# Thirty-two expert tiles planned from the counts of twelve batches and begun inside the last attention batch; the other 47 planned, and the padding rows written, during tiles

## The chip, the cores and the metric

The kernel runs on one core of one Trainium2 chip. The metric is the device time of one execution in microseconds: 578.91 us, the median of 3 runs (578.73 to 579.76).

## What is computed

Sixteen batches of 128 tokens with 256 features go through attention (with a low-rank adapter ahead of it), a second conditioned matmul, a router that picks the best 4 of 16 experts for each token, and those experts.

```python
x = x + attn(cond(x, W, A[idx], Bm[idx], scalings[idx]), Wq, bq, Wk, bk, Wv, bv, Wo, bo)   # 16 heads, causal
h = x @ W2[id] + b2[id]
logits = h @ router_weight.T + router_bias
top_val, top_idx = top_k(logits, 4);  score = softmax(top_val)
gate_up = h @ gate_up_proj[e] + gate_up_proj_bias[e]
gate = min(gate_up[..., ::2], 7);  up = clip(gate_up[..., 1::2], -7, 7)
out = ((up + 1) * gate * sigmoid(1.702 * gate)) @ down_proj[e] + down_proj_bias[e]
x = x + sum over the token's 4 experts of score * out
```

## The kernel before

The program has two stages. In the **attention stage** every engine runs `step(i)` once for each batch, and three batches overlap in a step: `proj` is the projection of batch i+1, `attn` the attention of batch i, `tail` the output projection, second matmul and router of batch i-1. The order of the pieces in a step is written out by hand for each engine. At the end of a batch VectorE chooses the four experts (`choose`), adds the batch to the running counts (`ranked`), and works out rows and gates (`place`). GpSimd then scatters the batch's rows to `x_sorted` in DRAM with four indirect DMAs (`scatter`), where each expert has 17 tiles of 128 rows.

In the **tile stage** `NT = 79` tiles of 128 rows run. A tile is loaded by SyncE into one of `RING = 8` slots (`load`), transposed on TensorE (`xt`), multiplied with the expert's gate and up weights (`gate_up`), biased and clipped on VectorE, sent through the sigmoid on ScalarE and the two products on VectorE, transposed again (`ht`), multiplied with the down weights (`down`), scaled on VectorE, and added by GpSimd to `out` and `more_rows` in turn with an accumulating indirect DMA (`add`). On TensorE, step t holds `xt(t+1)`, `down(t-3)`, `ht(t-2)`, `gate_up(t)`. The load of tile t+8 waits until the add of tile t has landed, since it takes its slot.

Between the stages stands a serial stretch. After the last batch's `place`, TensorE makes the total counts; VectorE turns them in 12 dependent steps into a table of each tile's expert and position (the plan); SyncE and ScalarE write 8 padding tiles each behind the experts' rows (`pad_behind`, line 265); TensorE puts the plan on one row, VectorE copies it, and SyncE waits for plan, scatters and pads before `load(0)` (line 350). TensorE fills part of that stretch with matmuls whose result nobody reads (`keep_busy`, line 428; `linger` puts some between the pieces of the last batches):

```python
def linger(i, first=0, drain=0, last=0):
    if isinstance(i, int):
        keep_busy({-1: first, B - 1: drain, B: last}.get(i, 0), onesb, causal)
```

Lines that the steps below touch: 386 and 393 (GpSimd's masked keys and scatters), 415 (adds), 444 to 470 (tail pieces on TensorE), 645 `xt`, 652 `gate_up`, 660 `ht`, 667 `down`, 753 (exponentials of the gates on ScalarE), 756 (a first sigmoid, which brings its table), 996 (VectorE takes `gate_up`'s bank), 239 (an engine reads the plan into registers).

## Time and profile before

| | us |
|---|---|
| median of 3 runs | 578.91 |
| the profiled execution | 577.89 |
| its span, first to last instruction | 576.1 |
| attention stage, to the end of the step of batch 15 | about 278 |
| from there to the first tile's transposes | about 27 |
| tile stage on TensorE, 79 tiles | about 243 |
| last adds, sum of `out` and `more_rows` | about 27 |

The rows of the next section but one come from this profiled execution. Times count from the first instruction. A matmul's end is modelled; the time between starts is the safer reading. "idle before <-releaser" tells how long an engine had nothing to do before a group, and what ended it. The clock in a window is TensorE's granted clock as a share of full speed: 1.00 is 2.4 GHz, 0.50 is 1.2 GHz.

### The profile page before, as it was taken

What the parts mean: (1) busy time and instruction counts of PE and PEld (TensorE: products, weight loads), DVE (VectorE), ACT (ScalarE), POOL (GpSimd) and SP (SyncE); (2) the same over time, 40 slices, a digit from 0 to 9 for tenths busy, and PEclk for the clock granted to TensorE, in tenths of its full rate; (3) what the DMA queues carried; (4) which work ended last, traced back from release to release, by engine and by line L of the source; (5) the groups of instructions that cost most, each with busy time, mean ns of one, the idle gap of its engine ahead of it and who ended that gap; (6) DMA issues with size and microseconds to landing.
All of it is one profiled execution on the core that took longest, in us unless ns stands there. A gap on an engine that the chain in (4) does not pass through costs nothing.

```text
span 576.1 us, 11761 instructions
## 1 busy us (share of the span) xinstructions
PE 533.1 (93%) x2832; PEld 343.7 (60%) x2833; DVE 412.2 (72%) x1122; ACT 251.7 (44%) x817; POOL 261.8 (45%) x196
## 2 busy tenths in 40 slices
PE   9999999999999999999967999999999999999910
PEld 4676666776666677666523666666666666666500
DVE  0667877777787777788523888888878888788812
ACT  2665565566556556656202333333333333333300
POOL 2321555444455544445530555555455455554530
PEclk9999999999999999999987999999999999999965
DMA  6923554344555434445262355455545554555359
GB/s 209 324 76 130 179 179 140 109 152 136 177 178 169 138 114 150 140 166 166 70 215 78 67 96 88 82 93 93 85 89 90 94 93 81 91 94 94 55 137 330
DMA packets 55160, 75.52 MB, mean 131 GB/s; under 512 B 8530, under 2 KB 45906, under 8 KB 54866
## 3 DMA queue, kind: packets, MB, share of 16 engines
q1 hardware_dynamic: 40434, 54.84, 30.9%
q0 software_dynamic: 14448, 19.31, 18.3%
q10 hardware_dynamic: 256, 1.12, 0.6%
q8 instruction: 9, 0.15, 0.1%
q14 instruction: 13, 0.11, 0.1%
HBM read 49.39 MB, written 28.23 MB: 135 GB/s over the span
## 4 chain that ended last, share of the span: by engine, by line
PE 87%; DMA 4%; DVE 3%; issue 2%; SPq 1%; ACTq 1%; ACT 1%; POOL 0%; DVEq 0%; POOLq 0%
PE bank L652 24%; PE bank L667 11%; PE bank L519 9%; PE bank L536 6%; PE bank L503 6%; PE bank L526 5%; PE bank L496 4%; PE bank L645 3%; PE bank L660 3%; PE bank L444 3%; PE bank L458 2%; PE bank L428 2%; PE bank L497 2%; PE bank L510 2%; DMA We<-more_rows 1%
## 5 line engine op out<-in xcount | busy, mean ns | idle before, releaser
L652 PE MATMUL bank<-We,PT 128*128 x316 | 150.3, 598 | 0.0
L386 POOL TENSOR_TENSOR kM<-kT,small 128x1024 f32<-128x1024 f32 x32 | 60.1, 1898 | 130.1 <-ACT kT L717 130.1
L704 ACT ACTIVATE P<-P,nmax 128x128 f32<-128x128 f32 x256 | 92.1, 393 | 46.6 <-DVE nmax L803 46.5
L996 DVE TENSOR_TENSOR P<-bank,be 128x512 f32<-128x512 f32 x79 | 54.5, 690 | 46.2 <-PE bank L652 44.4
L667 PE MATMUL bank<-We,PT 128*128 x316 | 81.5, 381 | 1.5 <-ACT PT L776 1.5
L763 ACT ACTIVATE PT<-bank 128x256 f32<-128x256 f32 x79 | 30.4, 384 | 116.6 <-PE bank L645 116.6
L652 PEld LDWEIGHTS bank<-We,PT 128*128 128x128 f32 x316 | 54.4, 192 | 38.3 <-issue 38.3
L393 POOL DMA_INDIRECT x_sorted<-x,slot_row x64 | 63.8, 997 | 28.3 <-issue 16.3
L519 PE MATMUL bank<-kM,qT 128*128 128x512 f32 x128 | 64.0, 605 | 0.0
L667 PEld LDWEIGHTS bank<-We,PT 128*128 128x128 f32 x316 | 54.0, 190 | 7.0 <-issue 3.0
L772 ACT ACTIVATE W<-P 128x256 f32<-128x256 f32 x79 | 32.9, 416 | 56.5 <-DVE P L999 56.5
L415 POOL DMA_INDIRECT out_rows<-WqT,kM x20 | 32.1, 1604 | 47.9 <-DVE WqT L1006 45.7
L711 ACT ACTIVATE PT<-bank 128x512 f32<-128x512 f32 x64 | 37.9, 592 | 28.9 <-PE bank L526 26.8
L415 POOL DMA_INDIRECT out_rows<-WoT,kM x20 | 32.1, 1606 | 33.1 <-DVE WoT L1006 30.3
L645 PEld LDWEIGHTS bank<-small,kM 128*128 128x128 f32 x140 | 19.7, 143 | 44.0 <-issue 43.2
L803 DVE TENSOR_REDUCE nmax<-P 128x4 f32<-128x512 f32 x64 | 43.8, 684 | 1.7
L415 POOL DMA_INDIRECT more_rows<-WqT,kM x20 | 31.5, 1575 | 28.0 <-DVE WqT L1006 25.4
L798 DVE TENSOR_TENSOR P<-bank,patterns 128x512 f32<-128x512 f32 x64 | 43.3, 676 | 0.4 <-PE bank L519 0.4
L536 PE MATMUL bank<-PT,vpad 128*32 128x128 f32 x512 | 40.4, 279 | 0.8 <-ACT PT L711 0.8
L526 PE MATMUL bank<-small,P 128*128 128x128 f32 x256 | 39.5, 277 | 0.1
L1011 DVE SCALAR_TENSOR_TENSOR W<-W,kM,P 128x256 f32<-128x256 f32 x70 | 33.9, 485 | 2.8 <-ACT W L772 0.8
L1016 DVE SCALAR_TENSOR_TENSOR W<-P,W 128x256 f32<-128x256 f32 x79 | 33.6, 425 | 2.7
(118 smaller groups left out, 860.0 us busy)
## 6 DMA issues: line engine op xcount, KB each, us to landing
We<-in_experts SPq DMA_DIRECT2D x16, 768.0 KB, 5.1
kM<-x_sorted SPq DMA_DIRECT2D x70, 136.5 KB, 2.3
be<-in_expert_biases SPq DMA_DIRECT2D x16, 384.0 KB, 6.0
W<-in_W SPq DMA_DIRECT2D x16, 256.0 KB
more_rows<-xb SPq DMA_DIRECT2D x1, 2176.0 KB, 9.2
xT<-in_xT SPq DMA_DIRECT2D x16, 128.0 KB
xrow<-in_x SPq DMA_DIRECT2D x16, 128.0 KB
b<-in_b SPq DMA_DIRECT2D x16, 128.0 KB
```

The costliest lines, as they stand in the source:

```text
L386: pool.tensor_tensor(out=kM[:, c], in0=kT[:, c, :].unsqueeze(1).broadcast_to([128, CH, S]), in1=kmask[:].unsqueeze(2).broadcast_to([128, C ...
L393: pool.indirect_dma_start(out=x_sorted, out_offset=bass.IndirectOffsetOnAxis(ap=slot_row[bp][:, j:j + 1], axis=0), in_=x2[bp][:], in_offse ...
L415: pool.indirect_dma_start(out=(out, more_rows)[t % ACCS], out_offset=bass.IndirectOffsetOnAxis(ap=xg[t % RING][:, H:H + 1].bitcast(I32), a ...
L519: pe.matmul(SC[g][:], qT[:, c, :], kM[:, c, n:n + GH, :].rearrange("p e t -> p (e t)"), start=True, stop=True).then_inc(z["scores_ready"], 1)
L526: m = pe.transpose(PB[g % 2][:, n * S:(n + 1) * S], P[:, g, n, :], ident[:])
L536: m = pe.matmul(PB[g % 2][at_row:at_row + 2 * HD, 0:S], v, PT[g % 2][:, n, :], start=(n % 2 == 0), stop=(n % 2 == 1))
L652: m = pe.matmul(GU[par][:], xgT[par][:, c * 128:(c + 1) * 128], We[:, bass.ds(e * WE + c * 2 * D, 2 * D)], start=(c == 0), stop=(c == C - 1))
L667: m = pe.matmul(YB[par][:, 0:H], hhT[par][:, c * 128:(c + 1) * 128], We[:, bass.ds(e * WE + (C * 2 * D + c * H), H)], start=(c == 0), stop ...
L704: m = act.activation(P[:, g, n, :], P[:, g, n, :], ACT.Exp, bias=nmax[:, g, n:n + 1], accum_out=summed)
L798: dve.tensor_tensor(out=P[:, g], in0=SC[g][:].rearrange("q (h t) -> q h t", h=GH), in1=causal.rearrange("q (h t) -> q h t", h=GH), op=ALU. ...
L803: dve.tensor_reduce(out=nmax[:, g], in_=P[:, g], axis=AX.X, op=ALU.max, negate=True).then_inc(z["max_done"], 1)
L996: dve.tensor_tensor(out=g2, in0=GU[par][:], in1=be[:, bass.ds(expert(0) * BE, 2 * D)], op=ALU.add)\
```

## The change

- **Early plan.** When batch 12 is ranked, TensorE also makes the counts of the 12 batches before it. In the step of batch 14 VectorE counts only full tiles from them (`tiles_of` to `in_range`) and so knows 32 tiles. In the step of batch 15 the plan is put on a row and copied, and SyncE issues `load(0)` behind `scores_ready` of all batches.
- **First tiles inside batch 15.** `xt(0)`, `xt(1)` and `gate_up(0)` stand in the step of batch 15; tiles 1 to 4 alternate with the tail pieces of batch 15. The fillers of the last two steps and of the stretch between the stages go.
- **Late plan.** Rank, counts and plan of the other 47 tiles are made in tiles 3 to 14, the matmuls in a free part of the `down` banks, the VectorE steps behind or ahead of a tile's own. The exponentials of batch 15's gates come after tile 5's sigmoid, with a table load before and after them.
- **GpSimd** scatters batch 15 between adds 9 to 12 instead of ahead of all adds; batch 14's scatters stay ahead of add 0.
- **SyncE** writes all 16 pads, 8 between `load(1)` and `load(2)`, 8 between `load(2)` and `load(3)`; ScalarE writes none.
- Several tile buffers move to memory that is free earlier (`gu` to `WT` and `WvT`, `xgT` to `xT`, the plan to `BT[0]`).

```diff
+PLAN_COLS = 96
+EARLY = 32
+EARLY_B = 12
+PLAN_STEP = EARLY_B + 2
+STATIC = 2 * RING
+        ntilef = sb("ntilef", [128, E])
...
-        xgT = halves(PT[0])
-        gu = [P[:, 2 + i].rearrange("p h s -> p (h s)").rearrange("p (k d) -> p k d", k=2) for i in range(2)]
+        xgT = [flat(xT[0]), flat(xT[1])]
+        gu = [flat(w).rearrange("p (k d) -> p k d", k=2) for w in (WT, WvT)]
...
+                if isinstance(i, int) and i == B - 1:
+
+                    sp.wait_ge(s_plan, PLAN1)
+                    for p in range(2):
+                        sp.wait_ge(s_scattered[p], 16 * TOPK * (EARLY_B // 2))
+                    sp.wait_ge(z["scores_ready"], B * G)
+                    load(0)
...
+            steps(sp, 0, B + 1, 1, 13, step)
+
+            load(1)
+            sp.wait_ge(s_tinit, 16)
+            sp.wait_ge(s_first_pad, 1)
+            pad_behind(0, E // 2)
+            load(2)
+            pad_behind(E // 2, E)
+            load(3)
+
+            sp.wait_ge(s_plan, PLAN2)
+            for par in range(2):
+                sp.wait_ge(s_scattered[par], 16 * TOPK * (B // 2))
+            sp.wait_ge(s_pads, 16 * E)
+            with sp.Fori(0, NT // RING - EARLY // RING) as j:
+                load(j + EARLY // RING)
             load(NT // RING)
...
-            steps(pool, -1, B + 2, 3, B - 1, step)
+            steps(pool, -1, B + 1, 3, B - 1, step)
...
-            for t in range(NT):
+            for t in range(SCATTER_AT):
+                add(t)
+
+            stand_alone(pool, (z["slotrow_done"], B), (z["token_done"], B), (z["gate_done"], B))
+            for j in range(TOPK):
+                scatter_one(B - 1, (B - 1) % 2, j)
+                add(SCATTER_AT + j)
+            for t in range(SCATTER_AT + TOPK, NT):
                 add(t)
...
                 wait(pe, z["v_done"], b + 3 if within(b, 2) else B)
+                if isinstance(b, int) and b == EARLY_B:
+                    pe.matmul(M[1][:, E:2 * E], onesb[:], selsum[:], start=True, stop=True)
                 pe.matmul(M[1][:, 0:E], tri[:], sel[:], start=True, stop=False)
                 pe.matmul(M[1][:, 0:E], onesb[:], selsum[:], start=False, stop=True).then_inc(z["rank_ready"], 1)
...
+            def down(t, par, e):
+                wait(pe, f["hhT_done"], t + 1)
+                wait(pe, f["yb_done"], t - 1)
+                if isinstance(t, int) and t == RANK_AT:
+                    late_rank(par)
+                if isinstance(t, int) and t == COUNTS_AT:
+                    late_counts(par)
+                if isinstance(t, int) and t == ROW_AT:
+                    late_plan_row(par)
...
+                if first_tiles(i):
+
+                    pe.wait_ge(s_plan, PLAN1_TILES)
+                    pe.wait_ge(z["oT_done"], i)
+                    for w in range(2):
+                        m = pe.matmul(M[0][0:1, w * (PLAN_AT + EARLY):(w + 1) * (PLAN_AT + EARLY)], tile_of[:, w:w + 1],
+                                      ident[:, 0:PLAN_AT + EARLY], start=True, stop=True)
+                    m.then_inc(s_planrow, 1)
...
-                    linger(i, drain=2)
+                if first_tiles(i):
+                    pe.wait_ge(z["mask_done"], B * G)
+                    xt(0, 0, 0, 0)
+                    pe.wait_ge(s_plan, PLAN1)
+                    early_experts.append(experts_of(mybir.EngineType.PE, 0))
...
+                if first_tiles(i):
+                    xt(1, 1, 1, 0)
+                    pe.wait_ge(s_experts, 16 * 2 * E)
+                    gate_up(0, 0, early_experts[0](0))
...
-            steps(pe, -1, B + 2, 3, B - 1, step)
...
-            keep_busy(8, onesb, causal)
...
-            keep_busy(20, onesb, causal)
...
+            steps(pe, -1, B, 3, 13, step)
+
+            e = early_experts[0]
+            t_rank(B - 2)
+            t_rinv(B - 1)
+            xt(2, 0, 2, 0)
+            gate_up(1, 1, e(1))
+            t_wo(B - 1)
+            xt(3, 1, 3, 0)
+            pe.wait_ge(z["evac_done"], B * G)
+            ht(0, 0)
+            t_x1T(B - 1, 1)
+            gate_up(2, 0, e(2))
+            t_w2(B - 1, 1, B // 2 - 1)
+            xt(4, 0, 4, 0)
+            ht(1, 1)
+            gate_up_half(3, 1, e(3), 0)
+            t_x2T(B - 1, 1)
+            gate_up_half(3, 1, e(3), 1).then_inc(f["gu_ready"], 1)
+            t_lg(B - 1)
+            xt(5, 1, 5, 0)
+            ht(2, 0)
+            pe.wait_ge(z["lg_done"], B)
+            down(0, 0, e(0))
+            pe.wait_ge(z["x1_done"], B)
+            down(1, 1, e(1))
+            gate_up(4, 0, e(4))
...
+            steps(act, -1, B, 3, B - 1, step)
+
+
             act.activation(scratch[:], small[:, 0:1], ACT.Sigmoid)
-            pad_behind(act, mybir.EngineType.Activation, E // 2, E)
...
+            sig(0, 0)
+            xt_out(2, 0)
+            sig(1, 1)
+            xt_out(3, 1)
+            ht_out(0, 0)
+            evac(two(x1T), M[0][:, 0:C * S], "x1T_ready", "x1T_done", B - 1, "x2_ready", B - 1)
+            sig(2, 0)
+            xt_out(4, 0)
+            ht_out(1, 1)
+            evac(two(x2T), M[0][:, 0:C * S], "x2T_ready", "x2T_done", B - 1, "lg_ready", B - 1)
+            sig(3, 1)
+            xt_out(5, 1)
+            ht_out(2, 0)
...
+            for t in range(4, GATES_AT):
+                tstep(t, t % 2, t // 2)
+            gates(B - 1)
+            act.activation(scratch[:], small[:, 0:1], ACT.Sigmoid)
+            steps(act, GATES_AT, NT + 1, GATES_AT, NT - 3, tstep)
...
+            def late_counts(par):
+                dve.tensor_tensor(out=first_pad, in0=YB[par][0:1, H:H + E], in1=ebase[0:1], op=ALU.add).then_inc(s_first_pad, 1)
+                then(dve.tensor_scalar(out=cnt[:], in0=YB[par][:, H:H + E], scalar1=127.0, scalar2=None, op0=ALU.add))
...
+                if plan_step(i):
+                    tiles_of()
+                if first_tiles(i):
+                    assert n[0] == PLAN1_TILES
+                    dve.wait_ge(s_planrow, 1)
+                    then(dve.tensor_copy(plan_rows[:, :, 0:PLAN_AT + EARLY],
+                                         M[0][0:1, 0:2 * (PLAN_AT + EARLY)].rearrange("o (w t) -> o w t", w=2)))
+                    assert n[0] == PLAN1
...
+                if plan_step(i):
+                    left_of_early()
...
+            e = experts_of(mybir.EngineType.DVE, 0)
+            gub(0, 0, e(0))
+            evac(B - 1, 3)
+            ranked(B - 2, M[1][:, 0:E])
+            norm(B - 1)
+            gclip(0, 0)
+            uclip(0, 0)
+            gub(1, 1, e(1))
+            gclip(1, 1)
+            x1_out(B - 1, 1, B // 2 - 1)
+            uclip(1, 1)
+            glu(0, 0, 0, e(0))
+            glu(1, 1, 1, e(1))
+            gub(2, 0, e(2))
+            gclip(2, 0)
+            x2_out(B - 1, 1, B // 2 - 1)
+            uclip(2, 0)
+            glu(2, 0, 2, e(2))
+            place_slots(B - 2, 0)
+            place_gates(B - 2, 0)
+            logits(B - 1)
+            gub(3, 1, e(3))
+            gclip(3, 1)
+            y_out(0, 0, 0, 0, e(0))
+            uclip(3, 1)
+            glu(3, 1, 3, e(3))
+            y_out(1, 1, 0, 1, e(1))
+            choose(B - 1)
...
+                if t == RANK_AT + 2:
+                    wait(dve, f["y_ready"], RANK_AT + 1)
+                    ranked(B - 1, YB[u % 2][:, H:H + E])
+                if t == COUNTS_AT + 2:
+                    wait(dve, f["y_ready"], COUNTS_AT + 1)
+                    late_counts(u % 2)
+                if t == ROW_AT + 2:
+                    assert n[0] == PLAN2_TILES
+                    wait(dve, f["y_ready"], ROW_AT + 1)
+                    wait(dve, s_planrow, 2)
+                    then(dve.tensor_copy(plan_rows[:, :, PLAN_AT + EARLY:PLAN_AT + EARLY + LATE_COLS],
+                                         YB[u % 2][0:1, H:H + 2 * LATE_COLS].rearrange("o (w t) -> o w t", w=2)))
...
+                if t == RANK_AT + 3:
+                    place_slots(B - 1, 1)
+                if t == RANK_AT + 5:
+                    place_gates(B - 1, 1)
+                if t == COUNTS_AT + 2:
+                    tiles_of()
+                if t == COUNTS_AT + 3:
+                    late_running_count()
+                if t == COUNTS_AT + 4:
+                    experts_past()
+                    late_hops()
+                if t == COUNTS_AT + 5:
+                    pick_expert()
+                    skipped(hop)
+                if t == COUNTS_AT + 6:
+                    late_tile()
+                    in_range()
+            tile_steps(dve, mybir.EngineType.DVE, STATIC // RING, (NT - 1) // RING, NT + 2, tstep)
 
...
+LATE_COLS = NT - EARLY
+RANK_AT = 3
+COUNTS_AT = 5
+ROW_AT = 12
+GATES_AT = 6
+SCATTER_AT = 9
+PLAN1_TILES = 14
+PLAN1 = 15
+PLAN2_TILES = 28
+PLAN2 = 29
```

**TensorE, end of the attention stage.** Before, behind batch 15's router logits (`bank<-sel` is the rank, `bank<-selsum` the counts):

```order
L428 MATMUL bank<-patterns 128x512 x7
L478 MATMUL bank<-sel,patterns 128x16 [waits v_done,selsum_done,sel_done]
L479 MATMUL bank<-selsum,patterns 128x16
L428 MATMUL bank<-patterns 128x512 x2
L629 MATMUL bank<-selsum,patterns 128x16 [waits rank_done,selsum_done]
L428 MATMUL bank<-patterns 128x512 x8
L635 MATMUL bank<-small,tile_of 1x128 [waits plan_steps]
L635 MATMUL bank<-small,tile_of 1x128
L428 MATMUL bank<-patterns 128x512 x20
L645 MATMUL bank<-small,kM 128x128 [waits tile_loaded0,experts_loaded]
L645 MATMUL bank<-small,kM 128x128
```

Now, a little behind the end of the step of batch 15, `bank<-small,kM` being `xt`, `bank<-We,xT` `gate_up`, `bank<-WoT,oT` the output projection of batch 15 and `bank<-small,W_0` `ht`:

```order
L594 MATMUL bank<-small,kM 128x128 [waits xgT_done,tile_loaded2]
L594 MATMUL bank<-small,kM 128x128
L601 ISA [waits xgT_done]
L601 MATMUL bank<-We,xT 128x512
L601 ISA
L601 MATMUL bank<-We,xT 128x512
L482 MATMUL bank<-WoT,oT 128x256 [waits v_done,rank_done,oT_done]
L482 MATMUL bank<-WoT,oT 128x256
L594 MATMUL bank<-small,kM 128x128 [waits xgT_done,tile_loaded3]
L594 MATMUL bank<-small,kM 128x128
L612 MATMUL bank<-small,W_0 128x128 [waits hh_done,evac_done]
L612 MATMUL bank<-small,W_0 128x128
```

The counts, the plan's row and the filler matmuls are gone from this place, and what stands there alternates between tiles 0 to 3 and pieces of batch 15.

**GpSimd, last scatters and first adds.** Before (line 393 scatters, line 415 adds):

```order
L393 DMA x_sorted<-x_0,slot_row 34816x273 [waits gate_done,slotrow_done,token_done]
L393 DMA x_sorted<-x_0,slot_row 34816x273 x3
L393 DMA x_sorted<-x_1,slot_row 34816x273 [waits gate_done,slotrow_done,token_done]
L393 DMA x_sorted<-x_1,slot_row 34816x273 x3
L415 DMA out_rows<-WqT,kM 2176x256 [waits yb_done,pad_rows_stored,x1_stored0,x1_stored1]
L415 DMA more_rows<-WqT,kM 2176x256 [waits yb_done]
```

Now (line 415 scatters, line 442 adds), batch 14's scatters and the first adds:

```order
L403 TENSOR_TENSOR xb<-xrow,biases 128x256 [waits x1_done,late_loaded1]
L415 DMA x_sorted<-x_0,slot_row 34816x273 [waits gate_done,slotrow_done,token_done]
L415 DMA x_sorted<-x_0,slot_row 34816x273 x3
L442 DMA out_rows<-WqT,kM 2176x256 [waits yb_done,pad_rows_stored,x1_stored0,x1_stored1]
L442 DMA more_rows<-WqT,kM 2176x256 [waits yb_done]
L442 DMA out_rows<-WoT,kM 2176x256 [waits yb_done,rows_added0]
```

Batch 15's four scatters have left; batch 14's four still stand ahead of the first add.

**SyncE's queue, between the loads of tiles 15 and 16.** Before, in the loop of the tile stage, with no other DMA between two loads:

```order
L350 ISA [waits rows_added0]
L350 DMA kM<-x_sorted 128x273
L350 ISA [waits rows_added1]
L350 DMA kM<-x_sorted 128x273
L217 REGISTER_ALU
```

Now:

```order
L335 DMA WkT<-x_sorted 128x273
L339 TENSOR_LOAD BT [waits first_pad_rows_known,spare_tile_stored]
L343 ISA
L343 DMA x_sorted<-in_pad_tile 16x2184
L343 ISA
L343 DMA x_sorted<-in_pad_tile 16x2184
...
L343 DMA x_sorted<-in_pad_tile 16x2184
L343 ISA
L343 DMA x_sorted<-in_pad_tile 16x2184
L249 TENSOR_LOAD BT
L335 ISA [waits rows_added0]
L335 DMA kM<-x_sorted 128x273
```

Eight pads and two register reads stand between two loads of tiles; the same stands between tiles 23 and 24.

## Rows read from the trace of the kernel before

**Rows 1.** Windows: stretch, us, busy us per engine, TensorE clock, DMA share, GB/s.

```profile
248.00:265.00 17.00, 16.87 (x119) 11.91 (x120) 12.95 (x41) 10.19 (x36) 8.76 (x8) 1.00 0.45 145
265.00:282.00 17.00, 15.70 (x107) 9.55 (x103) 13.90 (x47) 8.64 (x31) 7.50 (x9) 1.00 0.36 139
...
343.00:540.00 197.00, 197.00 (x785) 121.57 (x785) 165.32 (x393) 69.82 (x196) 104.07 (x66) 1.00 0.51 89
```

**Rows 2.** TensorE timeline: start us, us, work, xcount, [idle before <-releaser].

```profile
292.14 0.60 PE L635 MATMUL bank<-small,tile_of 128*1 128x128 f32 x4 [1.90 <-DVE tile_of L982]
...
305.13 0.66 PE L645 MATMUL bank<-small,kM 128*128 128x128 f32 x2 [6.28 <-DMA kM<-x_sorted]
```

**Rows 3.** Chain that ended last, 285 to 330 us: start, us, what.

```profile
296.10 6.08 DMA x_sorted<-in_pad_tile
...
302.97 2.02 DMA kM<-x_sorted
...
306.90 3.29 PE bank L652 x4
...
315.14 0.22 PE bank L645 x2
315.36 0.87 PE bank L667 x4
...
319.47 1.72 PE bank L652 x4
```

**Rows 4.** Windows of 2 us behind the first idle stretch.

```profile
292.00:294.00 2.00, 1.86 (x8) 0.82 (x9) 0.50 (x2) 0.00 (x0) 1.70 (x2) 0.71 0.92 290
294.00:296.00 2.00, 2.00 (x7) 0.67 (x5) 0.00 (x0) 0.00 (x0) 0.98 (x2) 0.50 0.86 229
296.00:298.00 2.00, 2.00 (x10) 0.86 (x9) 0.00 (x0) 0.00 (x0) 0.00 (x0) 0.93 0.95 323
```

**Rows 5.** VectorE timeline, columns as in rows 2.

```profile
260.79 0.29 DVE L829 COPY oT<-bank 64x128 f32<-64x128 f32 x1 [1.04 <-PE bank L536]
...
288.22 0.23 DVE L895 TENSOR_TENSOR prod<-onehot,rank 128x64 f32<-128x64 f32 x1
...
289.59 0.15 DVE L971 TENSOR_SCALAR cnt<-bank 128x16 int32<-128x16 f32 x1
...
291.94 0.15 DVE L982 TENSOR_SCALAR tile_of<-t_r 128x1 f32<-128x1 f32 x1
```

**Rows 6.** Timelines of ScalarE, GpSimd and SyncE's queue, columns as in rows 2.

```profile
287.33 1.28 ACT L756 ACT_TABLE_LOAD   x1
288.63 0.20 ACT L756 ACTIVATE scratch<-small 128x1 f32<-128x1 f32 x1
...
290.50 0.96 POOL L393 DMA_INDIRECT x_sorted<-x,slot_row  x1 [1.73 <-DVE x L913]
...
294.32 0.97 POOL L393 DMA_INDIRECT x_sorted<-x,slot_row  x1 [0.30 <-issue]
317.83 1.62 POOL L415 DMA_INDIRECT out_rows<-WqT,kM  x1 [22.54 <-DVE WqT L1006]
...
290.45 6.02 SPq L265 DMA_DIRECT2D x_sorted<-in_pad_tile  x8
302.97 3.49 SPq L350 DMA_DIRECT2D kM<-x_sorted  x7
...
321.78 6.62 SPq L350 DMA_DIRECT2D kM<-x_sorted  x3
```

**Rows 7.** Timeline of the steady tiles, columns as in rows 2.

```profile
327.07 0.38 PE L645 MATMUL bank<-small,kM 128*128 128x128 f32 x2
...
330.09 0.38 PE L645 MATMUL bank<-small,kM 128*128 128x128 f32 x2
```

**Rows 8.** Tile loads, line 350, over the span.

```profile
DMA to landing us min/median/max: 1.9/2.4/3.4
```

**Rows 9.** Groups, 340 to 530 us: busy us, mean ns, idle before.

```profile
L996 DVE TENSOR_TENSOR P<-bank,be 128x512 f32<-128x512 f32 x64 | 44.2, 691 | 24.6 <-PE bank L652 22.9 <-issue 1.1
```

## What the change will do to the time

> **What bounds the kernel now.** I read the windows first, to see which engine is full in which stage; then TensorE's timeline between the stages, to see what it waits for; then the chain that ended last, to see who is behind that; then the other engines' rows there, for the price of each piece that moves. In the attention stage TensorE is busy 16.87 of 17 us, in the steady tile stage 197.00 of 197.00, and VectorE only 165.32 [rows 1]. A tile costs TensorE 330.09 - 327.07 = 3.02 us [rows 7]. So both stages go by TensorE's work, and time can only come out between them. There TensorE is idle for 1.90 us, does matmuls that nobody reads, and is idle again for 6.28 us before tile 0's transposes at 305.13 [rows 2]. The chain there runs over the pads, which land at 296.10 + 6.08 = 302.18, SyncE's register read of the plan until 302.97, and the first load (2.02) [rows 3]. On top, the clock has fallen: the gate-up matmuls of tile 0 take 3.29 us, those of tile 4, at full clock, 1.72 [rows 3].
>
> **The yardstick.** Tile work from tile 4 on is a train of 3.02 us steps, so the gain is how much earlier that train stands after the last disturbance. Before, gate_up(4) starts at 319.47 [rows 3] and tile 8's transposes would be due 6.04 + 1.72 later, at 327.2 (they start at 327.07 [rows 7]). All times below are on that clock; the profiled execution took 577.89, 1.0 us under the median.
>
> **Part 1, the early plan.** It adds 15 small steps on VectorE and a scan of batch counts. Twelve such steps take 291.94 + 0.15 - 289.59 = 2.50 us before, 0.21 each [rows 5]. Those ahead of the wait of 1.04 us at 260.79 [rows 5] are hidden by it and by TensorE, which is full there; about 4 stand behind it, and the copy of the plan one step later: 0.9 us on VectorE. The step of batch 15 is VectorE's, not TensorE's (13.90 of 17 busy, TensorE down to 15.70 [rows 1]), so I charge **0.8 us**; bounds 0 and 3.1 (all 15). The loads of tiles 0 to 7 go out at about 270 and are 0.53 us apart [rows 6], ready long before 275.
>
> **Part 2, tiles between the pieces of batch 15.** I laid the new order out by hand with the durations of before: 1.72 for a gate_up, 0.87 for a down (and for an output projection, as wide), 0.22 for two transposes [rows 3], 0.69 for VectorE's bias add [rows 9] and 165.32/65.2 - 0.69 = 1.8 for its other five instructions on a tile [rows 1]. Gate_up(0) runs at 277.6, gate_up(1) to 281.9, batch 15's output projection to 282.8. ht(0) then waits for VectorE, which has two tiles' clips and batch 15's norm and residual ahead of tile 0's products: ready at 284.4, so TensorE idles 1.4 us. Gate_up(2), the tail pieces and gate_up(3) end at 290.2; down(0) waits for the logits at 290.7; gate_up(4) starts at **292.5**. That is 319.47 - 292.5 = **27.0 us** earlier, the 0.8 of part 1 already in it. Bounds: 28.8 (no idle, no 0.8 us) and 24.5 (the 1.4 us doubled, and the 3.1 us bound of part 1 less half of it hidden).
>
> **Part 3, GpSimd, and the load of tile 8.** VectorE now does batch 14's places behind three tiles' products: done at 290.5. GpSimd starts its scatter 0.9 us behind the last place (290.50 after 289.59, where the next instruction stands [rows 5, 6]), and four take 294.32 + 0.97 - 290.50 = 4.79 us [rows 6]: 291.4 to 296.2. Add(0), ready at 292, is queued behind them, starts at 296.5, and lands 321.78 - 317.83 = 3.95 us after its start [rows 6]: 300.5. Only then may SyncE load tile 8, 2.4 us [rows 8]: 302.9. TensorE wants it at 292.5 + 1.72 + 6.04 = 300.3. **Loss 2.7 us**; bounds 0.5 (adds landing faster, places 2 us earlier) and 4. Batch 15's scatters between adds 9 to 12 make GpSimd busy 1.62 + 1.27 = 2.9 of 3.02 us: hidden.
>
> **Part 4, the late plan on VectorE.** 25 small steps enter tiles 5 to 14: 8 places at 1.37 in all (288.22 to 289.59 [rows 5]) and 17 at 0.2: 4.8 us. VectorE's idle time is 24.6 us in 64 tiles, 0.38 each [rows 9], 3.8 in ten tiles; in tiles 5, 7 and 14 it also waits for the down of the tile but one before, 1.1 us later than it would take the bank. Its results may come 1.8 us late before TensorE's ht waits. I get a worst lateness of about 2.8, at tile 9: **loss 1.0 us**; bounds 0 and 4.8. ScalarE's two table loads, 1.28 each [rows 6], and the exponential take 2.8 us between tiles 5 and 6, where ScalarE has 3.02 - 69.82/65 = 1.95 of each tile free [rows 1] and TensorE waits for tile 8: nothing, if that cover stands; 1 us if not. The rows show the first sigmoid starting 0.02 us behind the end of the load [rows 6]. The Trainium skill ("ScalarE: Activation LUTs", What ACT_TABLE_LOAD costs) adds a drain of 1.38 us to every 1.28; by that the pair would take 5.3 us and the sum would be about 1 us worse.
>
> **Part 5, the pads on SyncE's queue.** Eight pads take 6.02 us to issue [rows 6]. When add(7) has landed (time T), SyncE issues load(15), 0.5; reads the first pad rows, 0.7; issues eight pads, 6.0; reads the plan, 0.7: load(16) goes out at T + 7.9 and lands at T + 10.3. Before, add(0) landed at 321.78 and tile 9's transposes, the matching ones, ran at 330.09 [rows 6, 7]: T + 8.3. **Loss 2.0 us** at tile 24, and 3.0 at tile 16, whose T is late by part 4; bounds 0.2 each (pads issued as fast as loads, (3.49 - 0.33)/6 = 0.53 apart [rows 6]) and 4.5 each (the slowest landing, 3.4 [rows 8], and adds slowed by the pads' traffic). Behind tile 16 the next loads are free at once, so each block costs once. The Trainium skill ("DMA: Bandwidth & Descriptors", Issuing engines are not separate DMA queues) says that a second issuing engine saves only sequencer time. That is the time that counts here: with eight pads on ScalarE's queue as before, neither block would stand ahead of a load.
>
> **Part 6, the clock.** After the 1.90 us of idleness the clock reads 0.71, 0.50 and 0.93 in three windows of 2 us [rows 4]: 0.58 + 1.00 + 0.14 = 1.7 us of full-speed work lost. The new order has four idle stretches, 1.4, 2.7, 3.0 and 2.0, one on either side of 1.90 at the least. I take two falls, **3.4 us**; bounds 0 and 6.8. The old falls are already in the yardstick.
>
> **Sum.** 27.0 - 2.7 - 1.0 - 5.0 - 3.4 = 14.9 us. 577.89 - 14.9 = 563.0 in the profiled execution, 564.0 against the median. Nothing changes behind tile 31; the 27 us after the last tile stay.
>
> **Rivals.**
> *All of it hides.* The pads go out faster, add(0) lands in time, the clock stays. Then 27.0 stands, less 1 for VectorE: 552 to 553. For it: the bounds of parts 3 and 5 nearly touch zero, and the clock needs idle stretches that then aren't there. Against it: four scatters ahead of add(0) are fixed by the order.
> *More is lost to the loads.* The pads' traffic (DMA share 0.92 with two queues of them [rows 4]) slows adds and scatters, both blocks cost 4.5 instead of 2.5 on average, and the clock falls four times: 564.0 + 4.0 + 3.4 = 571.
> *Slower than before.* Pads move DRAM to DRAM in few long pieces, and load(16) queues behind their data. If eight pads hold SyncE's queue for longer than their issue, each block costs more; the gain of 27.0 - 3.7 - 3.4 = 19.9 is gone once a block costs 10 us, pads landing at T + 16 instead of T + 8. The 16 pads of before landed 12 us after the first was issued, so eight would have to be slower than sixteen were. At 12 us a block: 583.
> *It doesn't start early.* SyncE's load(0) waits for plan, scatters of twelve batches and the last scores; if one of these came only with the end of batch 15, tiles would begin near 290 instead of 277.6, and the losses of parts 3 to 6 stay: 577.
>
> **How the numbers follow.** Forecast (558 to 569) 0.55; all hides (551 to 558) 0.25; more lost (569 to 575) 0.12; no early start 0.03; slower 0.05. The range of 8 in 10 runs from 552 to 571: it holds the forecast, most of the first rival and a part of the second. A measurement of this kernel can tell about 0.2%, 1.2 us, from no change. Faster: 0.93; within: 0.02; slower: 0.05.
>
> **What would show it.** Gate_up(0) should start near 277 and TensorE idle about 1.4 us before ht(0), for VectorE. Tile 8's transposes should wait 2 to 3 us for a load that waited for add(0), and GpSimd should be scattering batch 14 when tile 0's result is ready. Tiles 16 and 24 should wait for loads issued behind eight pads. The windows of those waits should show a clock below 1.00. VectorE should be busy over 90% in tiles 5 to 12, and be waited for by ht around tile 9. I am wrong if the tile train from tile 4 to 31 has no stop (then 552), or if pads hold more than themselves.

## The result, and the profile after

The changed kernel takes 572.5 us (median of 7 runs, 570.88 to 575.95) against 578.91 (7 runs, 578.68 to 579.76): a ratio of 0.9894, 95% interval 0.987 to 0.9918. It is faster, by 6.4 us and not by 14.9, and 572.5 lies above the range of 552 to 571.

The profiled execution took 573.35 us, with a span of 571.5 in place of 576.1. One number can be followed through both traces: how much earlier ht(t), tile t's second transposes, starts than before. I read it from TensorE's rows of the two traces.

| | before | after | earlier by |
|---|---|---|---|
| ht(0) | 312.95 | 288.99 | 24.0 |
| ht(4) | 325.13 | 303.51 | 21.6 |
| ht(5), just behind tile 8's transposes | 328.15 | 309.61 | 18.5 |
| ht(12) | 349.30 | 332.66 | 16.6 |
| ht(14), behind tile 16's | 355.35 | 344.75 | 10.6 |
| ht(22), behind tile 24's | 379.52 | 374.07 | 5.5 |
| ht(78), the last | 547.63 | 542.12 | 5.5 |

So the gain is made, and then given back in four places. From tile 22 to the last nothing changes, as forecast. Behind the last tile something does, which was not forecast: the span is shorter by 4.6 us only, since 0.9 go there. Most of it stands on SyncE's queue, whose last two issues ahead of the last read take 1.00 and 3.54 us in place of 0.80 and 2.82; why is open. What TensorE waits for in 262 to 400 in the kernel after (line and tile waited for, then us in total, times, longest; line 594 is `xt`, 518 the rank of batch 13, 612 `ht`, 643 `down`):

```profile
PE bank L594 <- DMA kM<-x_sorted: 9.7, 3, 3.7
PE bank L518 <- DVE vpad L985: 1.8, 1, 1.8
PE bank L612 <- DVE W L1077: 1.6, 1, 1.6
PE bank L643 <- ACT PT L833: 1.1, 2, 0.6
```

The three loads are those of tiles 8, 16 and 24, which the prediction named. The second line it did not have. It is at 268.53, where the step of batch 15 begins on TensorE; the result it waits for is the last of VectorE's step of batch 14. VectorE's timeline in that step (start, us, operation, output and inputs, idle time before):

```profile
259.64 0.42 DVE L973 TENSOR_TENSOR x<-bank,b 128x256 f32<-128x256 f32 x1 [1.54 <-PE bank L496]
259.98 1.11 DVE L1124 SCALAR_TENSOR_TENSOR t_r<-t_e,small 128x1 f32<-128x1 f32 x1
261.13 1.82 DVE L1126 TENSOR_TENSOR t_r<-t_r,t_s 128x1 f32<-128x1 f32 x1
262.98 0.29 DVE L953 COPY oT<-bank 64x128 f32<-64x128 f32 x1
...
267.43 0.62 DVE L1133 SCALAR_TENSOR_TENSOR hop<-early_left 128x15 f32<-128x15 f32 x1
267.98 0.41 DVE L985 TENSOR_TENSOR vpad<-bank,biases 128x256 f32<-128x256 f32 x1
```

Two steps of the early plan, on 128x1 elements, take 1.11 and 1.82 us. The copy behind them starts at 262.98, where that of before started at 260.79 [rows 5]. GpSimd's timeline at the same time:

```profile
259.19 3.75 POOL L410 TENSOR_TENSOR kM<-kT,small 128x1024 f32<-128x1024 f32 x2 [7.43 <-ACT kT L809]
```

The masked keys are two instructions of 1.9 us each, to about 261.07 and 262.94. VectorE's two slow steps end with them, at 261.09 and 262.95. TensorE waits for this at 268.53, and its clock falls there (timeline, then windows with the clock behind POOL's column, 1.00 being 2.4 GHz and 0.50 being 1.2 GHz):

```profile
268.53 0.17 PE L518 MATMUL bank<-sel,patterns 128*128 128x16 bf16 x1 [1.83 <-DVE vpad L985]
```
```profile
268.00:270.00 2.00, 1.47 (x7) 1.00 (x8) 1.93 (x6) 0.06 (x1) 0.69 (x1) 0.96 1.01 408
270.00:272.00 2.00, 2.00 (x7) 0.38 (x6) 1.93 (x6) 1.58 (x8) 0.00 (x0) 0.50 0.39 153
272.00:274.00 2.00, 2.00 (x8) 1.60 (x8) 1.14 (x4) 1.65 (x8) 0.00 (x0) 0.68 0.00 1
```

That clock costs 0.08 + 1.00 + 0.64 = 1.7 us of full-speed work. How late TensorE is by then is read from the four transposes of the step's third group, in the kernel after, in the kernel before, and in run e1_swap below, where the two steps are not held and the instruction ahead of the masked keys starts within 0.03 us of this execution's:

```profile
278.38 0.60 PE L566 MATMUL bank<-small,P 128*128 128x128 f32 x4
274.26 0.60 PE L526 MATMUL bank<-small,P 128*128 128x128 f32 x4
275.35 0.60 PE L566 MATMUL bank<-small,P 128*128 128x128 f32 x4
```

So 4.1 us are gone before the first tile's `gate_up`; 3.0 of them are the two held steps with what follows from them, and 1.1 are left without. Not all of the 1.7 us of the clock is in the 4.1: in run e3_scatter_between the steps are held in the same way, the clock stays at 1.00, and these transposes start at 276.93 in an execution that runs 0.5 us ahead of this one. By that the fall makes TensorE about 0.9 us later here.

The later losses stand in one chain, from the trace's chain of waits (start, us, what):

```profile
301.77 3.79 DMA out_rows<-WqT,kM
305.72 2.67 DMA kM<-x_sorted
308.44 0.44 PE bank L594 x2
...
315.94 0.70 DVEq L249
316.79 0.70 DVE WT L1050
...
323.18 3.87 DMA more_rows<-WoT,WkT
327.19 0.33 SPq L335
327.63 0.52 SPq L339
328.33 0.63 SPq L343
...
333.99 0.53 SPq L249
334.68 3.71 DMA kM<-x_sorted
338.44 0.69 PE bank L594 x2
```

Read it from the top: add(0) lands at 305.56, load(8) lands, tile 8's transposes start. VectorE's plan steps and a register read of 0.70 (DVEq L249) make tile 8 late. Add(7) lands at 327.05, SyncE issues load(15), reads the pad rows, issues eight pads, reads the plan; load(16) goes out 7.6 us after add(7) landed and lands 3.71 later. The transposes of tiles 16 and 24 with their waits, and the windows with TensorE's clock behind them:

```profile
338.44 0.69 PE L594 MATMUL bank<-small,kM 128*128 128x128 f32 x2 [3.67 <-DMA kM<-x_sorted]
368.19 0.44 PE L594 MATMUL bank<-small,kM 128*128 128x128 f32 x2 [3.21 <-DMA kM<-x_sorted]
```
```profile
338.00:340.00 2.00, 1.56 (x7) 1.03 (x8) 0.00 (x0) 0.38 (x1) 0.54 (x1) 0.53 0.86 168
340.00:342.00 2.00, 2.00 (x7) 1.42 (x6) 0.43 (x2) 0.00 (x0) 0.00 (x0) 0.62 0.47 139
...
368.00:370.00 2.00, 1.81 (x7) 1.41 (x8) 0.00 (x0) 0.69 (x2) 0.00 (x0) 0.71 0.38 93
370.00:372.00 2.00, 2.00 (x6) 0.97 (x5) 1.30 (x3) 0.38 (x1) 0.40 (x1) 0.50 0.28 70
```

### The profile page after: what moved, and what is told of

It is laid out like the page before. It is cut to its first block and busy times, and to the rows that moved or that the text cites. A ratio compares the mean times of both kernels' runs of the same rounds, so it can differ in the third digit from the quotient of the medians.

```text
span 571.5 us, 11594 instructions
## 1 busy us (share of the span) xinstructions
PE 522.5 (91%) x2774; PEld 339.7 (59%) x2776; DVE 415.2 (73%) x1139; ACT 253.7 (44%) x820; POOL 261.3 (46%) x196
## 5 line engine op out<-in xcount | busy, mean ns | idle before, releaser
L601 PE MATMUL bank<-We,xT 128*128 x316 | 149.8, 596 | 0.0
L643 PE MATMUL bank<-We,PT 128*128 x316 | 83.6, 388 | 3.0 <-ACT PT L833 2.6
L415 POOL DMA_INDIRECT x_sorted<-x,slot_row x64 | 63.9, 998 | 39.1 <-DVE x L1044 22.2
L601 PEld LDWEIGHTS bank<-We,xT 128*128 128x128 f32 x316 | 54.4, 192 | 37.9 <-issue 37.8
L823 ACT ACTIVATE xT<-bank 128x256 f32<-128x256 f32 x79 | 30.3, 383 | 93.1 <-PE bank L594 93.1
L643 PEld LDWEIGHTS bank<-We,PT 128*128 128x128 f32 x316 | 54.7, 192 | 9.9 <-issue 5.6
L1050 DVE TENSOR_TENSOR WT<-bank,be 128x512 f32<-128x512 f32 x40 | 27.6, 690 | 18.9 <-PE bank L601 16.8
L594 PE MATMUL bank<-small,kM 128*128 128x128 f32 x140 | 27.2, 276 | 9.7 <-DMA kM<-x_sorted 9.7
L1050 DVE TENSOR_TENSOR WvT<-bank,be 128x512 f32<-128x512 f32 x39 | 26.9, 689 | 10.7 <-PE bank L601 10.6
L828 ACT ACTIVATE PT<-WT 128x256 f32<-128x256 f32 x40 | 16.7, 416 | 39.1 <-DVE WT L1055 39.1
```

The lines of the kernel that those rows point to most:

```text
L415: pool.indirect_dma_start(out=x_sorted, out_offset=bass.IndirectOffsetOnAxis(ap=slot_row[bp][:, j:j + 1], axis=0), in_=x2[bp][:], in_offse ...
L594: m = pe.transpose(XTB[par][:, c * 128:(c + 1) * 128], xg[slot][:, c * 128:(c + 1) * 128], ident[:])
L601: return pe.matmul(GU[par][:], xgT[par][:, c * 128:(c + 1) * 128], We[:, bass.ds(e * WE + c * 2 * D, 2 * D)], start=(c == 0), stop=(c == C ...
L643: m = pe.matmul(YB[par][:, 0:H], hhT[par][:, c * 128:(c + 1) * 128], We[:, bass.ds(e * WE + (C * 2 * D + c * H), H)], start=(c == 0), stop ...
L1050: dve.tensor_tensor(out=g2, in0=GU[par][:], in1=be[:, bass.ds(e * BE, 2 * D)], op=ALU.add)\
```

## The experiments

The theory: four independent losses (VectorE held behind GpSimd's masked keys; tile 8's load behind add(0) behind four scatters; two blocks of eight pads ahead of loads; a clock that falls behind the waits). The rival: a tile train that starts earlier only meets its loads earlier, so that removing one loss moves it to the next. Each edit is against the kernel after, where nothing else is said. The kernel before took 579.02 us beside the first four runs (e0 to e3), 579.28 beside e4, e5_three and e7, and 579.48 beside e8, e5_again and e9, so a difference across these groups is good to some tenths of a us.

**The kernel after, again**, as the yardstick of the next three.

> The changed kernel itself, unchanged, beside the experiments on the same chip. Expected: 572.5 us, as before (570.9 to 576.0 over seven runs), with the two long VectorE steps (1.11 and 1.82 us) and the three waits for loads again.

Measured: 574.54 us (572.81 to 575.03), ratio 0.991 (0.9887 to 0.9934), with the two long steps (1.11 and 1.82 us) and the three waits for loads (2.83, 3.86 and 3.62 us) again.

**The two plan steps ahead of GpSimd's masked keys.**

```diff
+                if plan_step(i):
+                    early_tile()
                 if tail:
                     x2_out(i - 1, q, th)
-                if plan_step(i):
-                    early_tile()
```

> Edit: in the step of batch 14 the two plan steps that compute t_r stand ahead of x2_out instead of behind it, so that they run before GpSimd begins its masked keys (L410). Theory A (a VectorE instruction with two inputs in SBUF stands until GpSimd's running tensor operation ends): both take 0.2 us, VectorE is 2.7 us earlier at the end of the step, TensorE's idle 1.83 us before the rank of batch 12 and the half clock behind it (1.7 us of work) are gone, tile 8's transposes start near 304 instead of 308.4, time 572.5 - 4.5 = 568. Rival B (the step of batch 14 simply has too many new VectorE steps): the same number of steps, so no change, 572.5 within 1.

Measured: 569.89 us (567.87 to 570.95), ratio 0.9833 (0.9804 to 0.9862), 4.65 us under the yardstick. VectorE's timeline:

```profile
258.04 0.14 DVE L1124 SCALAR_TENSOR_TENSOR t_r<-t_e,small 128x1 f32<-128x1 f32 x1
258.22 0.16 DVE L1126 TENSOR_TENSOR t_r<-t_r,t_s 128x1 f32<-128x1 f32 x1
```

The same two instructions on the same data take 0.14 and 0.16, 0.8 us before the masked keys start. TensorE's wait of 1.83 us (ahead of the rank of batch 13, which the expectation calls that of batch 12) is gone, and so is the fall of the clock at 268.

The rival is right in one place. At ht(4) this train stands 3.3 us ahead of that of the kernel after, at ht(22) 2.8. At tile 16 it loses 7.7 us in place of 6.0: it waits 4.16 us for the load, and the windows from 334 to 342 read 0.65, 0.50, 0.50 and 0.65, 3.4 us of full-speed work.

**The same place, one tensor input each.** The second operand becomes a scalar per partition, and the operation with it `tensor_scalar`.

```diff
-                then(dve.scalar_tensor_tensor(out=t_r[:], in0=t_e[:], scalar=float(RT), in1=tile_id, op0=ALU.mult, op1=ALU.add))
+                then(dve.tensor_scalar(out=t_r[:], in0=t_e[:], scalar1=float(RT), scalar2=tile_id[:, 0:1], op0=ALU.mult, op1=ALU.add))
...
-                then(dve.tensor_tensor(out=t_r[:], in0=t_r[:], in1=t_s[:], op=ALU.subtract))
+                then(dve.tensor_scalar(out=t_r[:], in0=t_r[:], scalar1=t_s[:, 0:1], scalar2=None, op0=ALU.subtract))
```

> Edit: the same two plan steps stay where the change put them, but are written as TENSOR_SCALAR with the second operand as a per-partition scalar, so that each has one tensor input. Theory A: with one tensor input they don't wait for GpSimd: 0.2 us each, time 568 as with the swap. Rival B: no change, 572.5. A third outcome, that any VectorE instruction reading and writing SBUF waits there, would leave the two at 1.1 and 1.8 us and the time at 572.5 while the swap still gains.

Measured: 571.25 us (567.29 to 572.63), ratio 0.9855 (0.9806 to 0.9904), 3.3 us under the yardstick, and only just clear of its runs (the slowest here 572.63, the fastest there 572.81). VectorE's timeline, which is the firmer evidence:

```profile
259.43 0.20 DVE L1124 TENSOR_SCALAR t_r<-t_e,small 128x1 f32<-128x1 f32 x1
259.67 0.21 DVE L1126 TENSOR_SCALAR t_r<-t_r,t_s 128x1 f32<-128x1 f32 x1
```

The order is that of the kernel after, and GpSimd is in its masked keys, but nothing is held. So it is neither the place nor the plan's arithmetic by itself: it is two tensor inputs in SBUF while GpSimd's instruction runs. The Trainium skill ("SBUF — State Buffer", Who interferes with whom) says as much: a VectorE instruction with two SBUF inputs contends with a GpSimd instruction that reads SBUF, since its second input comes through a read interface that both share and that one of them holds at a time; with at most one SBUF input, and outside VectorE's two-port modes, it does not contend. These three traces agree: 1.11 and 1.82 us, 0.14 and 0.16, 0.20 and 0.21.

**The hold by itself, in the kernel before.** Two VectorE instructions with two inputs are added there, their results used by nobody; VectorE's steps 13 and 14 are written out.

```diff
+                if isinstance(i, int) and i == B - 2:
+                    dve.scalar_tensor_tensor(out=t_r[:], in0=small[:, 0:1], scalar=float(RT), in1=tile_id, op0=ALU.mult, op1=ALU.add)
+                    dve.tensor_tensor(out=t_s[:], in0=small[:, 0:1], in1=tile_id, op=ALU.subtract)
```

> The kernel before, with two VectorE instructions of 128x1 elements and two inputs in SBUF added behind the second norm's residual add of batch 14, where GpSimd's masked keys run (their results are used by nobody), and VectorE's steps 13 and 14 written out instead of looped. No plan, no tile is moved. Theory A, a VectorE instruction with two inputs in SBUF is held until GpSimd's instruction is through: the two take together about 3 us instead of 0.3, the evacuation behind them starts at 262.6 to 263.0 instead of 260.79, TensorE waits about 1.8 us in that step, and the time is 580.5 to 583 us (579.0 plus 1.8, plus up to 1.7 if the clock falls). Theory B, the two long steps in the kernel after had to do with the plan's own dependences or data: here they take 0.15 each and the time is 579.0 us (578.5 to 579.8).

Measured: 579.91 us (579.2 to 580.78) against 579.28, ratio 1.0008 (0.9998 to 1.0018): no difference. Neither theory had it right:

```profile
259.36 1.11 DVE L943 SCALAR_TENSOR_TENSOR t_r<-small 128x1 f32<-128x1 f32 x1
260.40 0.15 DVE L944 TENSOR_TENSOR t_s<-small 128x1 f32<-128x1 f32 x1
260.56 0.29 DVE L829 COPY oT<-bank 64x128 f32<-64x128 f32 x1
```

The first is held, the second is not, and the copy starts when it would anyway. The second follows the first without a gap, so it seems to get in before GpSimd's second instruction; the next run puts that to the test. In the kernel after it first waits for the first one's result.

**The same, chained**: the second reads the first one's result and waits for its semaphore. The first one's `then_inc` of that semaphore, and a later wait for it that counts one more, are not shown below; the line taken out is that of the run above.

```diff
-                    dve.tensor_tensor(out=t_s[:], in0=small[:, 0:1], in1=tile_id, op=ALU.subtract)
+                    dve.wait_ge(s_cnt, 1)
+                    dve.tensor_tensor(out=t_s[:], in0=t_r[:], in1=tile_id, op=ALU.subtract)
```

> The run before this one put two independent VectorE instructions with two SBUF inputs under GpSimd's two masked-keys instructions in the kernel before: the first was held (1.11 us), the second (0.15) slipped in behind it at once, and no time was lost. In the kernel after, the second instruction waits for the first one's semaphore. Here the second one reads the first one's result and waits for its semaphore, all else the same. Theory A, the gap that this wait makes lets GpSimd's next instruction begin first, and the second instruction is then held for the whole of that one: 1.1 us and 1.8 us, the evacuation behind them starts about 262.5 (0.3 earlier or later with the phase) in place of 260.79, TensorE waits about 1.8 us for VectorE in that step, and the time is 580.5 to 583 us. Theory B, the second hold in the kernel after had another reason: 1.1 us and 0.15 us, no wait of TensorE, and 579.3 to 580 us as in the run before.

Measured: 581.2 us (580.19 to 582.39) against 579.48, ratio 1.0038 (1.0026 to 1.005): 1.7 us slower. VectorE's and TensorE's timelines:

```profile
259.43 1.11 DVE L943 SCALAR_TENSOR_TENSOR t_r<-small 128x1 f32<-128x1 f32 x1
260.57 1.82 DVE L945 TENSOR_TENSOR t_s<-t_r,small 128x1 f32<-128x1 f32 x1
...
267.12 0.17 PE L478 MATMUL bank<-sel,patterns 128*128 128x16 bf16 x1 [0.98 <-DVE vpad L861]
```

Both holds are back, to the hundredth, in a kernel without early plan, and the copy behind them now starts at 262.41. The wait on TensorE is 0.98 us, and not the 1.8 that theory A had. I put that down to four more plan steps which the kernel after has between the copy and the values' bias add, one of them (`hop`) slow too, 0.62 us for 0.17 in run e1_swap. The clock stays at 1.00 from 260 to 280 here. So the mechanism of the two holds is shown, without the early plan and without a fall of the clock: two small instructions cost 1.7 us of 579.

**Batch 14's scatters between adds 1 to 4** on GpSimd's queue. Its last residual add, which stood in the same step as those scatters, is written out ahead of this (not shown below).

```diff
-            for t in range(SCATTER_AT):
-                add(t)
+            add(0)
+            stand_alone(pool, (z["slotrow_done"], B - 1), (z["token_done"], B - 1), (z["gate_done"], B - 1))
+            for j in range(TOPK):
+                scatter_one(B - 2, 0, j)
+                add(1 + j)
+            for t in range(1 + TOPK, SCATTER_AT):
+                add(t)
```

> Edit: GpSimd scatters batch 14 between adds 1 to 4 instead of ahead of add 0. Theory (add 0 queued behind four scatters holds the load of tile 8): add 0 starts within 1 us of tile 0's result (298.5), tile 8's transposes no longer wait 2.83 us, the train stands 2.5 to 3 us earlier until tile 16, time 572.5 - 2.5 = 570. Rival (another wait takes its place: ScalarE's two table loads and VectorE's late plan lose the cover of that wait): a wait of 1 to 2 us appears at tiles 6 to 9 for VectorE's or ScalarE's result, time 571.5 to 572.

Measured: 567.59 us (567.32 to 569.45), ratio 0.981 (0.9785 to 0.9834), 6.95 us under the yardstick. GpSimd's timeline begins with the add:

```profile
296.79 1.64 POOL L443 DMA_INDIRECT out_rows<-WqT,kM  x1 [14.21 <-DVE WqT L1072]
298.73 0.98 POOL L415 DMA_INDIRECT x_sorted<-x,slot_row  x1 [0.30 <-issue]
```

In the kernel after, the scatters begin at 296.42 and add(0) at 301.77. Tile 8's transposes no longer wait: ht(5) stands 23.1 us earlier than before, and ht(4) 23.2. The 2.8 us of the wait are shown. Some of it is given back: between ht(5) and ht(12) this train loses 3.0 us, and that of the kernel after 1.9 (why, is shown with run e5_three). The rest of the gain I put down to the clock. The yardstick's execution has four falls of 1.7 us each, at 268, 308, 338 and 370; this one has only that behind tile 16. It did not fall at 268, behind a wait of 1.84 us, nor behind tile 24's of 2.93, and it could not fall behind tile 8's. The first two of these have nothing to do with the edit as far as is shown, so about half of the 6.95 us must not be put down to the scatters.

**The pads one by one**: one ahead of each load of tiles 16 to 31, the same bytes.

```diff
+                    if pads is not None:
+                        sp.dma_start(x_sorted[bass.ds(pads[u], 128)], a["pad_tile"]).then_inc(s_pads, 16)
...
-            pad_behind(0, E // 2)
-            load(2)
-            pad_behind(E // 2, E)
-            load(3)
+            load(2, pad_behind(0, E // 2))
+            load(3, pad_behind(E // 2, E))
```

> The kernel after, with one pad ahead of each load of tiles 16 to 31 on SyncE's queue in place of two blocks of eight pads ahead of the loads of tiles 16 and 24. The bytes that the pads move are the same. In the kernel after, TensorE waits 3.67 us for tile 16 and 3.21 us for tile 24, and behind each the clock falls (about 1.7 us each): its tile train loses 6.0 and 5.2 us there. Theory A, the loads are late because eight issues stand ahead of them on the queue: both waits go, the clock stays, and tiles 16 to 31 lose less than 1 us together; time 574.5 - 10 = 564.5 us (562 to 567). Theory B, the pads' traffic slows the adds and loads wherever they stand (the DMA share is 0.85 to 1.0 in 328 to 340): waits of 3 us or more stay, now spread over several tiles, and the time is 571 to 575 us.

Measured: 564.55 us (560.97 to 566.06), ratio 0.9736 (0.9693 to 0.9778): 10.0 us under the yardstick of 574.54. What TensorE waits for in 255 to 420, and a window over the place where the kernel after stood still:

```profile
PE bank L593 <- DMA kM<-x_sorted: 3.7, 2, 3.0
```
```profile
330.00:340.00 10.00, 9.97 (x43) 5.85 (x42) 8.17 (x21) 3.22 (x9) 8.13 (x7) 1.00 0.80 177
```

The 3.0 is tile 8, and 0.7 is left for tile 25. Tile 16 does not wait at all, at a DMA share still 0.80; 1.0 us is still lost between ht(12) and ht(15), with no wait to be seen, and I leave it open. By the train the two blocks cost 11.2 us in the kernel after, from ht(12) to ht(22), and 2.1 here, where theory A had less than 1. The issues ahead of the load were the cost, not the bytes, and two waits and two falls of the clock go together. At ht(12) this train already stood 0.9 us ahead of the yardstick's, which had a fall at 268 that this one had not.

**Three edits at once** (plan steps ahead, scatters between adds, pads one by one).

> The kernel after with three edits at once: the two plan steps of VectorE ahead of its second norm's residual add instead of behind it, the scatters of batch 14 between adds 1 to 4, and the pads one by one ahead of loads. If the three losses lie one behind the other and are independent, their gains add up: 4.65 us for the first alone (574.54 - 569.89), 6.95 for the second alone (574.54 - 567.59, of which I count 3.1 as the wait for tile 8 and the rest as a clock that happened to stay up), and about 10 for the third: 574.5 - 4.65 - 3.1 - 10 = 557 us (554 to 560). If, on the contrary, a tile train that starts earlier only runs into the loads earlier (they come at the pace of GpSimd's adds and SyncE's queue), most of the first two gains is given back: 562 to 566 us, with new waits for loads in tiles 8 to 24.

Measured: 557.88 us (556.94 to 558.11), ratio 0.963 (0.9612 to 0.9647), and 557.05 (556.45 to 557.67) when measured again (run e5_again). Its only wait above 0.7 us in the same stretch:

```profile
PE bank L617 <- DVE W L1082: 1.6, 1, 1.6
```

No load is waited for, and the clock reads 1.00 in all windows from 262 to 400. So the rival that losses only move on falls for the three together, but for 1.1 us between ht(5) and ht(12) (25.2 and 22.2 us earlier than before: 3.0 lost, where the kernel after loses 1.9). Of these, 0.8 us are lost from ht(5) to ht(6), 0.9 for 0.1, where tile 8's wait no longer covers ScalarE's two table loads (1.28 us each, the first from 301.84). VectorE then waits for ScalarE, and a `down` behind it for 0.51 us:

```profile
305.57 0.48 DVE L1077 SCALAR_TENSOR_TENSOR PT<-PT,kM,WT 128x256 f32<-128x256 f32 x1 [1.22 <-ACT PT L833]
305.76 0.18 PE L629 MATMUL bank<-selsum,patterns 128*128 128x16 bf16 x1 [0.51 <-ACT PT L838]
```

The sum came out 1 us above the forecast of 557.

**Registers read early**, on top of these three.

```diff
                 if t == RANK_AT + 2:
+                    e_next = experts_of(mybir.EngineType.DVE, 1)
...
-                    e = experts_of(mybir.EngineType.DVE, 1)
+                    e = e_next
```

> The same kernel as in run e5_three, as the yardstick for the next one on the same chip: 557.9 us (556.9 to 558.2).

> Run e5_three's kernel, with one edit: VectorE reads the expert numbers of tiles 8 to 15 into its registers ahead of tile 5, where it waits for TensorE for 1.02 us anyway, and not ahead of tile 8's bias add, where the trace of run e5_three shows 0.87 us of issue between two of its instructions. Theory A, this read is what makes TensorE wait 0.51 us ahead of a down at 313.19 (ScalarE waits for VectorE's clip, TensorE for ScalarE), and is part of the 0.77 us that the tile train loses at tile 8: that wait goes or shrinks, and the time is 557.1 to 557.5 us, 0.4 to 0.8 less than the yardstick. Theory B, VectorE's queue is late by the plan's steps anyway and the gain is given back at tile 9: the wait of 0.59 us at 317.07 grows by as much, and the time is the same within 0.2 us.

Measured: 556.93 us (556.04 to 557.91), ratio 0.9604 (0.9588 to 0.962), beside 557.05 for the yardstick and its 0.9611 (0.9596 to 0.9626). VectorE's bias add of tile 8, in the yardstick and here:

```profile
311.13 0.69 DVE L1055 TENSOR_TENSOR WT<-bank,be 128x512 f32<-128x512 f32 x1 [0.86 <-issue]
```
```profile
310.71 0.69 DVE L1055 TENSOR_TENSOR WT<-bank,be 128x512 f32<-128x512 f32 x1
```

The wait of 0.51 us ahead of a `down` is gone from the trace, and between ht(7) and ht(9) this train loses 0.7 us in place of 1.6. The medians differ by 0.1 us, less than either spread: the mechanism is in the trace, the gain in time stays open. At ht(78) this train stands 0.4 us ahead of the yardstick's, and yet its span is 0.9 us longer, so what comes behind the last tile varies by more than this edit is worth.

## Why the prediction was wrong

**The step that failed is part 1**, the early plan. It priced VectorE's steps at 0.21 each, read where GpSimd only issues DMAs [rows 5, 6], and charged 0.8 us. In the place where they stand two of them take 2.9 us, held by GpSimd's masked keys, and a third 0.6; TensorE is 4.1 us late by 278, about 0.9 of it by a fall of the clock that part 6 did not count. The bound of 3.1 us came from the same row and did not reach it. With the two steps not held, 1.1 us are left (run e1_swap), near the 0.8 charged: the count of steps was right, the price of two of them was not. Undone in e1, and separately in e2, it gave back 4.65 and 3.3 us. Without it 572.5 would be about 568 to 569, inside the range (an estimate from these two runs).

**Part 2, the train.** Gate_up(0) starts at 281.50 (forecast 277.6) and gate_up(4) at 297.56 (292.5). 3.9 of the 5.1 us are part 1 (3.3 of them come back in run e1_swap, where gate_up(0) starts at 278.22); 1.2 lie in the order laid out by hand, 16.1 for 14.9. TensorE idles 1.62 us ahead of ht(0) for VectorE, where I had 1.4: this part had the right mechanism. Gain at gate_up(4): 21.9, not 27.0, and below the lower bound of 24.5. The bounds don't follow from their terms either: 27.0 + 1.4 + 0.8 is 29.2, not 28.8, and 27.0 - 1.4 - (1.55 - 0.8) about 24.9.

**Part 3, tile 8.** Scatters from 296.42, add(0) behind them, a wait of 2.83 us for 2.7, both ends 5 us later. Right; the train loses 3.1 us there.

**Part 4, VectorE.** Two waits of 0.50 and 0.59 us, but the train loses 1.9 us between tiles 5 and 12, not 1.0. Missing was a register read of 0.85 us at tile 8. The waiting piece was `down`, behind ScalarE's copy behind VectorE's clip, and not `ht`. VectorE was 77% busy from 310 to 322 (9.29 of 12 us), with the register read in it, and 94% from 318 to 330 (11.24 of 12), so over 90% holds for the later tiles only. The two table loads were covered by tile 8's wait, as forecast. In run e5_three that cover is gone, and the train loses 0.9 us there, where I had 1. The exponential starts 0.02 us behind the end of its table load, as the sigmoid did in [rows 6]; of the drain of 1.38 us that the Trainium skill ("ScalarE: Activation LUTs", What ACT_TABLE_LOAD costs) adds, this trace shows nothing (ScalarE's timeline, after):

```profile
305.63 1.28 ACT L818 ACT_TABLE_LOAD   x1
306.93 0.20 ACT L818 ACTIVATE etop<-dtop 128x4 f32<-128x4 f32 x1
```

**Part 5, the pads.** Waits of 3.67 and 3.21 us for 3.0 and 2.0. The issue was sized well: load(16) goes out at T + 7.6 (I had T + 7.9). The landing was not: 3.71 us for 2.4, with the pads' traffic beside it. The bound of 4.5 each held.

**Part 6, the clock.** Two falls behind gate_up(4), as taken, at tiles 16 and 24 with 1.7 us each; the one at 268 was the third.

Summed along the train: 27.0 - 5.1 = 21.9 at gate_up(4); then 3.4 to tile 8 for 2.7, 1.9 for 1.0, 6.0 and 5.2 for the pad blocks with their clock for 4.7 and 3.7; 5.5 remain of 14.9, and 4.6 of them in the span. Of the 9.4 us missing from the train, 5.1 are in the first term, and the losses behind it were all a little larger than I took, none smaller. The rival "more is lost to the loads" (571) had the right size for a partly wrong reason; "slower" and "no early start" did not happen.

## What to carry to other kernels

A small instruction costs what stands beside it on the shared hardware, so price an added step from a row of the stretch where it will stand; ahead of a long GpSimd instruction, or with one tensor input, the same step took 0.14 to 0.21 us in place of 1.11 and 1.82. On a queue that feeds a bottleneck, eight issues in a row were a stall: two such blocks cost 11.2 us, and the same sixteen one by one between the loads 2.1 (run e4_pads_spread) and 0.8 (run e5_three, from ht(12) to ht(22)). When a change has several independent losses, find each by its own wait row, and ask what each wait covers: three edits of a few lines took this one from 6.4 to about 22 us.

## What was not expected of the hardware

- A VectorE instruction of 128x1 elements with two SBUF inputs took 1.11 and 1.82 us behind GpSimd's, and 0.15 when it followed a held one without a gap (run e7_stall_in_before), so one held instruction seems to let the next through. With a semaphore wait between the two, both were held (run e8_chained_in_before).
- The same wait did and did not cost clock. Behind 1.83 us at 268 the clock fell in the kernel after and its repetition, and stayed at 1.00 in runs e3_scatter_between and e4_pads_spread; behind 2.7 to 3.0 us at tile 8 it stayed in the kernel after and in run e1_swap, and fell in the kernel after's repetition, in run e2_one_input, and in run e4_pads_spread (0.90 as the mean of 300 to 310):

```profile
268.00:270.00 2.00, 2.00 (x8) 0.94 (x8) 1.90 (x5) 0.60 (x3) 0.15 (x1) 1.00 0.47 165
...
300.00:310.00 10.00, 7.02 (x26) 4.11 (x25) 6.38 (x18) 5.29 (x11) 6.34 (x4) 0.90 0.64 94
```

  Most falls took 1.7 us of full-speed work; those at tile 16 in runs e1_swap and e2_one_input took 3.4. The kernel after's runs spread by 5 us and those of run e5_three, which has no fall between 262 and 400, by 1.2; that the falls make this spread is likely and not shown. What decides whether the clock falls stays open.
- Adds landed in 3.7 to 3.9 us before 326 in the kernel after, and in 4.1 to 5.6 from 326 to 345, beside pads and batch 15's scatters. With the pads one by one they took 3.8 to 6.5 there (run e4_pads_spread), and still TensorE did not wait for tile 16. Which of the two kinds of traffic slows them is not tested.
